# First low-rank block of a macaron model: GpSimd's weight low parts one chunk a step behind VectorE's, the last three behind the last gate

### What does this kernel compute?

```python
def _L1_ffn_ref(x, U1, V1, U2, V2, b1, b2):
    P = jnp.einsum('bsh,hr->bsr', x, U1)          # 512 -> 128
    H = jnp.einsum('bsr,rf->bsf', P, V1) + b1     # 128 -> 2*1376
    gate, up = (H[..., :INTER], H[..., INTER:])
    act = jax.nn.silu(gate) * up
    Z = jnp.einsum('bsi,ir->bsr', act, U2)        # 1376 -> 128
    out = jnp.einsum('bsr,rh->bsh', Z, V2) + b2   # 128 -> 512
    return out
# x = x + 0.5 * _L1_ffn_ref(_layernorm(x), ...)
```

### What does the change do?

In the low-rank block, the 16 chunks were dealt out two a step in steps 9 to 11 and one a step in steps 12 to 21. Now each of steps 9 to 21 has one chunk (0 to 12), and step 22, the one behind the last gate, has the last three (13 to 15). This holds for ScalarE's high parts and GpSimd's low parts. GpSimd also waits, ahead of its chunk, until the low part of `h` of the same step is written. The attention stage behind waits at its start for the 12 chunks of the projections alone, and for all 16 only ahead of its output products.

```diff
--- before.py
+++ after.py
@@ -501,9 +501,10 @@
                 if not late:
                     return []
                 if self.layer:
-                    n = i - 9
-                    first = 2 * n if n <= 3 else n + 3
-                    return self.beside[first:first + (2 if n < 3 else 1)] if n >= 0 else []
+                    first = i - 9
+                    if first < 0:
+                        return []
+                    return self.beside[first:] if i == 2 * self.M else self.beside[first:first + 1]
                 per = -(-len(self.beside) // (2 * self.M))
                 return self.beside[i * per:(i + 1) * per]
 
@@ -845,6 +846,8 @@
                         st.split_lo_pool(pool, j, dst)
                     for n, t in self.ln_tiles(*self.at(i)) if self.layer else self.all_turns(i + 1):
                         ln_power(pool, n, t % 2)
+                    if self.layer and late:
+                        pool.wait_ge(f_lo, self.m0 + i)
                     for st, j, dst in late[ahead:]:
                         st.split_lo_pool(pool, j, dst)
 
@@ -1572,7 +1575,7 @@
 
         def b_tensor(pe):
             pe.wait_ge(f_mul, ffn1b.m0)
-            st_a1.ready(pe, A1_CHUNKS - 1)
+            st_a1.ready(pe, KC * 3 - 1)
             for i in range(5):
                 if i == 4:
                     pe.wait_ge(x_written, X4)
@@ -1620,6 +1623,7 @@
 
         def b_tensor_out(pe, b, tt, dst, part=WHOLE):
             if part[0] == 0:
+                st_a1.ready(pe, A1_CHUNKS - 1)
                 pe.wait_ge(b_o_lo, GR1 * (b + 1))
             for g in part:
                 w = (KC * 3 + g) * CH
```

### What does the profiler show before the change?

How to read it: one execution, slowest core, us unless ns; L and a number is a source line. 1 busy time by engine, 2 the same in 40 slices (tenths; PEclk the granted TensorE clock), 3 DMA queues, 4 the chain that set the end, 5 groups by cost and what they waited for, 6 DMA issues and landing times.

```text
span 1805.0 us, 32175 instructions
## 1 busy us (share of the span) xinstructions
PE 1741.9 (97%) x11116; PEld 1519.4 (84%) x11116; DVE 1098.3 (61%) x3305; ACT 1083.7 (60%) x3077; POOL 930.7 (52%) x1170
## 2 busy tenths in 40 slices
PE   7989999999999999999999999999999998899798
PEld 6779999999999999899899899989888776677567
DVE  6664565556456545645654664565566677888756
ACT  3355666566556656655765664566563263888964
POOL 5555545455544555554555554455542254877850
PEclk9999999999999999999999999999999999999999
DMA  4300021012001101200110120020011121000101
GB/s 150 108 24 7 14 64 36 1 41 65 7 18 59 36 1 48 65 1 19 59 36 1 48 65 1 19 72 23 1 59 59 42 66 41 1 2 2 37 12 47
DMA packets 35424, 65.79 MB, mean 36 GB/s; under 512 B 4032, under 2 KB 4672, under 8 KB 35264
## 3 DMA queue, kind: packets, MB, share of 16 engines
q1 hardware_dynamic: 35264, 63.73, 11.2%
HBM read 61.62 MB, written 2.10 MB: 35 GB/s over the span
## 4 chain that ended last, share of the span: by engine, by line
PE 74%; ACT 8%; DVE 8%; issue 6%; POOL 3%; DMA 0%; SPq 0%; DVEq 0%; POOLq 0%; ACTq 0%
PE bank L363 57%; PE bank L1102 6%; PE bank L1089 4%; PE bank L1104 3%; ACT s L1216 2%; ACT s L1739 2%; PE bank L1673 1%; DVE h L760 1%; PE bank L1644 1%; PE bank L1660 1%; DVE work L771 1%; DVE work L1321 1%; POOL h L838 1%; ACT h L683 1%; DVE x L1390 1%
## 5 line engine op out<-in xcount | busy, mean ns | idle before, releaser
L363 PE MATMUL bank<-W,oT 128*128 128x512 f32 x1632 | 432.1, 400 | 0.6 <-DVE x L1876 0.6
L1427 POOL TENSOR_TENSOR qk<-work,qk 128x512 fp32r<-128x512 f32 (+1 forms) x160 | 193.1, 1207 | 429.3 <-ACT qk L1207 429.3
L363 PEld LDWEIGHTS bank<-W,oT 128*128 128x128 f32 x1632 | 288.3, 189 | 48.5 <-DVE x L1876 1.1
L1223 ACT COPY pt<-bank 128x384 f32<-128x384 f32 x256 | 122.0, 477 | 322.7 <-PE bank L1089 322.0
L1419 POOL TENSOR_TENSOR work<-work,table 128x512 f32<-128x512 f32 (+1 forms) x160 | 191.3, 1195 | 133.7 <-ACT work L1202 133.7
L1216 ACT ACTIVATE s<-s,neg_max 128x128 f32<-128x128 f32 (+1 forms) x512 | 227.5, 445 | 50.1 <-DVE neg_max L1335 49.0
L363 PE MATMUL bank<-W,xnA 128*128 128x320 f32 (+1 forms) x1056 | 191.7, 336 | 2.8 <-DVE xnA L348 2.2
L1312 DVE TENSOR_TENSOR work<-bank,table 128x512 f32<-128x512 f32 (+1 forms) x160 | 102.0, 637 | 129.4 <-ACT work L1202 129.4
L363 PEld LDWEIGHTS bank<-W,xnA 128*128 128x128 f32 x1056 | 166.7, 189 | 15.9 <-DVE xnA L348 3.4
L363 PE MATMUL bank<-qk 128*128 128x256 f32 (+1 forms) x768 | 166.0, 351 | 0.9 <-POOL qk L1427 0.9
L1355 DVE COPY lvv<-bank 128x320 f32<-128x320 f32 x128 | 62.9, 491 | 169.6 <-PE bank L363 169.1
(11 more groups left out here) (111 smaller groups left out, 3499.6 us busy)
## 6 DMA issues: line engine op xcount, KB each, us to landing
raw<-in_weights SPq DMA_DIRECT2D x215, 256.0 KB, 2.7
x<-in_x SPq DMA_DIRECT2D x8, 256.0 KB, 5.6
out<-x SPq DMA_DIRECT2D x8, 256.0 KB, 2.1
row<-in_bias_rows SPq DMA_DIRECT2D x5, 256.0 KB, 2.9
table<-in_constants SPq DMA_DIRECT2D x4, 240.0 KB, 3.1
b_qk<-in_bias_rows SPq DMA_DIRECT2D x1, 512.0 KB, 3.7
b_val<-in_bias_rows SPq DMA_DIRECT2D x1, 256.0 KB, 2.8
table<-in_constants SPq DMA_DIRECT2D x1, 66.0 KB, 2.5
```

Source lines behind the costliest of these rows:

```text
L363: last = nc.tensor.matmul(out_ap, lhs(i), rhs(j), start=start and k == 0, stop=stop and k == 2)
L1223: nc.scalar.copy(pt0[:, k, :], bank[PT][:, 0:3 * P]).then_inc(a_pt, 1)
L1427: nc.gpsimd.tensor_tensor(lo, work[:, 2 + s, st.columns(what)], hi.bitcast(F32), ALU.subtract).then_inc(a_rope_lo, 1)
```

### What were the times without the change?

| what | value |
|---|---|
| median of 3 runs | 1808.23 us (1807.68 to 1809.49) |
| profiled execution | 1806.9 us, span 1805.0 us |
| TensorE busy | 1741.9 us (97%) |
| VectorE busy | 1098.3 us (61%) |
| ScalarE busy | 1083.7 us (60%) |
| GpSimd busy | 930.7 us (52%) |
| mean granted TensorE clock | 0.996 |
| share of the chain that ended last | PE 74%, ACT 8%, DVE 8%, issue 6%, POOL 3% |

### Did it help?

The kernel needs nearly the same time, 0.18% less.

| | before | after |
|---|---|---|
| median of 20 runs each | 1808.39 us | 1805.60 us |
| ratio of the two | | 0.9982 (95% interval 0.9976 to 0.9989) |
| span of the profiled execution | 1805.0 us | 1805.0 us |
| TensorE busy in it | 1741.9 us | 1739.7 us |
| TensorE's stretch through the rest of the block (below) | 46.22 us | 42.90 us |

By the ratio the kernel became 0.18% faster (0.11% to 0.24%, which is 2.0 to 4.3 us of 1808); the two medians lie 2.79 us apart. The 20 runs of before hold two of over 6000 us, which the ratio leaves out.

A forecast was written before the change was run, and what follows sets the result against it. TensorE was taken to bound the stage, at 2.04 us a step. The terms 1.75 + 1.7 - 0.25 gave 3.2 us saved (0.18%), for 1805.0 us, with a range of 1802.8 to 1807.8 us.

The forecast's parts named there:

- The one-chunk deal: Low-rank block: with one chunk a step, GpSimd's backlog of five subtractions in a row (7.54 us) would not arise.
- the wait would rarely bind: From step 12 on, GpSimd's new wait rarely holds it, since ScalarE's cast comes behind VectorE's low part anyway; no size given.
- read this from durations alone: Steps 12 and 13: VectorE's low parts, 1.80 and 1.76 us instead of 0.68, seem to stand until a GpSimd subtraction ends.
- The first output tile: Step 13: low part ends at about 1467.9 us, TensorE resumes at about 1468.5 instead of 1470.26, 1.75 us saved.
- The clock: Ten matmuls behind step 13's gap: 3.98 us, at full clock 2.27; a gap of about 1 us keeps it, 1.7 saved.
- ScalarE's three casts behind the last gate: Step 22: the casts (1.7 us) fit into ScalarE's 1.78 us of idle time; 0 to 0.4 us lost, 0.25 in the sum.
- the idle time brings the clock down: Step 13: clock 0.61 right behind the 2.58 us gap; about 1 us should not do that, as 1.23 us later did not.
- later collisions stay: From step 12 on the deal is as before, so later collisions remain; no size given.

### Why was the prediction right: one long wait and the half clock behind it?

**The cause.** Before the change GpSimd got two weight chunks a step in steps 9 to 11 and ran five subtractions of 128x512 in a row, 7.54 us. VectorE's low parts of `h` (a subtraction for the hidden tile `h`, once a step) in steps 12 and 13 each stood until a running subtraction ended, 1.80 and 1.76 us for an operation of 0.68. Each step takes the lateness of the one ahead of it, so the low-rank part for the first output tile came 1.83 us later than with the new deal. TensorE stood idle for 2.58 us. Its granted clock then fell: it was 0.61 and 0.54 in the two windows of 2 us behind, the lower of its two levels (1.2 GHz) for most of them. With the new deal the low parts take 0.75 and 0.94 us, the idle time is 0.77 us, and the clock stays at 1.00. TensorE's stretch from the low-rank product of the second half (step 9) to the first projection matmul of the attention is 3.32 us shorter, 46.22 to 42.90 us, and the kernel 0.18% faster (0.11% to 0.24%).

**Which part of the change does it.** The one-chunk deal does, as forecast. Without the new wait the kernel is as fast (0.9980 of before, interval 0.9972 to 0.9989, stretch 42.71 us); with the wait alone it is as slow as before (1.0003, interval 0.9994 to 1.0012, stretch 46.34 us). The forecast said that the wait would rarely bind. In the trace after, it ended 0.63, 0.63 and 0.76 us of GpSimd's idle time in steps 19, 21 and 22, all behind the first output tile. TensorE's later wait for the last four chunks was not tried alone. It can't have mattered at its old place: GpSimd's last subtraction ended at 1500.39 us, and the projection began at 1502.35.

**Is it GpSimd?** The forecast read this from durations alone. With GpSimd's first seven subtractions cut to 64 of 512 columns and everything else as before, the low parts took 0.69 us, the idle time 0.41 us and the stretch 42.47 us, although ScalarE still made its casts in twos. Loads are no rival either: in the kernel before, ScalarE waited 0.26 us for one, and was then idle for 1.05 us until VectorE's product of step 13.

The new deal doesn't keep the two engines apart. A low part of `h` that began while a subtraction ran ended 0.55 us behind it. In the trace after, the subtraction of step 11 ended at 1467.90 us and the low part at 1468.45, the next ones at 1470.19 and 1470.74. With the wait alone they ended at 1471.08 and 1471.63. What the deal changes is how much of the subtraction is still to come when the low part begins: 0.20 and 0.39 us of it. In the kernel before, the subtraction had begun only 0.05 us ahead of each low part, which gave the 1.80 and 1.76 us.

The Trainium skill, "SBUF — State Buffer", section "Who interferes with whom", says that a VectorE instruction with two inputs in SBUF contends with a GpSimd instruction that reads SBUF. The trace agrees: where the low part reads `work` and `h`, both in SBUF, it took up to 1.8 us instead of 0.68. VectorE's low-rank part, with one of its two inputs in PSUM, took 0.68 us from 1470.82 us on, while a GpSimd subtraction ran from 1470.73 to 1472.03 (in the kernel before with TensorE's gap filled by unused matmuls).

**The sum, term by term.** The first output tile was forecast 1.75 us earlier; it came 1.83 us earlier. The clock was forecast to give back 1.7 us on the ten matmuls behind the gap; it gave 1.54, since they take 2.44 us and not the 2.27 of a bare count. A loss of 0.25 us was set for ScalarE's three casts behind the last gate; they fitted in, and the rest of the stretch differs by 0.05 us. In all 3.32 us against 3.2; the small misses partly cancel.

**The clock's share.** That the idle time brings the clock down was an inference from one place. With eight matmuls that nobody reads put in the gap of the kernel before, and its end unmoved, the clock stayed at 1.00 and the ten matmuls took 2.41 us. In the two traces with a long gap here (2.58 and 2.69 us) the clock fell; in the four with 0.41 to 0.81 us it did not. The Trainium skill, "TensorE: Matmul & The Clock Gate", section "What's actually happening", says that the gate follows how busy TensorE has been recently; the pair with the long and the filled gap agrees (idle time 2.58 and 0.81 us, clock 0.54 and 1.00).

But a long gap doesn't always bring the clock down. In the attention stage TensorE has a gap of 2.60 us in every profiled execution. In the kernel before the clock stayed at 1.00 behind it; in the run with the filled gap it was 0.50 (first pair before, second pair that run):

```profile
1703.19 0.86 PE L1660 MATMUL bank<-pt,vz 128*32 128x256 f32 x16 [2.60 <-ACT pt L1732]
...
1704.00:1706.00 2.00, 1.73 (x26) 1.16 (x22) 0.99 (x3) 2.00 (x8) 1.48 (x3) 1.00 0.00 0
```

```profile
1703.14 1.51 PE L1664 MATMUL bank<-pt,vz 128*32 128x256 f32 x16 [2.60 <-ACT pt L1736]
...
1704.00:1706.00 2.00, 2.00 (x28) 1.14 (x20) 0.90 (x2) 1.65 (x6) 1.49 (x3) 0.50 0.00 0
```

So the 1.83 us of the output tile and the 1.54 us of the clock are not on the same footing. The second is lost only in an execution in which the clock falls at this place. It fell in both profiled ones with the long gap; how often it does in the others is open, and with it how much of the forecast's 1.7 us was luck. The whole-kernel times can't settle it: the gain of 2.0 to 4.3 us goes with the tile's 1.83 us and anything from a small share of the clock's 1.54 up to all of it, and the filled gap's ratio (0.9995, interval 0.9986 to 1.0004) can't resolve 1.5 us.

**What stays.** The forecast that later collisions stay held too. The timeline after, up to steps 17 and 19 (GpSimd's `rstd` of the layer norm, its second subtraction behind it, then VectorE's low part of `h`):

```profile
1479.04 0.93 POOL L328 TENSOR_TENSOR rstd<-var_eps,table 128x1 f32<-128x1 f32 x1 [3.08 <-DVE var_eps L316]
...
1481.40 1.28 POOL L272 TENSOR_TENSOR W<-raw,W 128x512 fp32r<-128x512 f32 x1 [0.17 <-POOL W L272]
...
1481.44 1.79 DVE L761 TENSOR_TENSOR h<-work,h 128x512 fp32r<-128x512 f32 x1
...
1485.09 0.93 POOL L328 TENSOR_TENSOR rstd<-var_eps,table 128x1 f32<-128x1 f32 x1 [2.41 <-DVE var_eps L316]
...
1487.44 1.28 POOL L272 TENSOR_TENSOR W<-raw,W 128x512 fp32r<-128x512 f32 x1 [0.17 <-POOL W L272]
...
1487.48 1.79 DVE L761 TENSOR_TENSOR h<-work,h 128x512 fp32r<-128x512 f32 x1
```

In both steps the two start within 0.04 us of each other, with GpSimd ahead. VectorE's ends 0.55 us behind GpSimd's each time: 1481.44 + 1.79 against 1481.40 + 1.28. GpSimd falls behind in the step two earlier (15 and 17): its program has `rstd` ahead of the chunk, and it stands idle for 3.08 and 2.41 us until VectorE has the variance. Then it does two chunks in a row, and the second meets the next low part. The new wait looks at the low part of the chunk's own step, written by then, and can't prevent it.

### What carries over to other kernels?

Deal out side work evenly to an engine that slows the critical one when both work at once: a backlog carries on into later steps and meets their critical operations too. Read the duration of the critical operation itself, step by step; where it doubles without any listed wait, look at what its neighbours were doing. Count a TensorE gap once for its length, and as a separate term, with a chance of its own, for the matmuls behind it at a lower clock. And compare a stretch with fixed ends inside the trace when the gain is of the size of the spread between runs.

### What did the runs show of the hardware?

The length of a gap did not by itself decide whether the clock fell. At the place of the change it fell behind 2.58 us (0.61 and 0.54 in the windows behind it) and behind 2.69 us in the run with the wait alone (0.53 and 0.62, ten matmuls at 3.90 us). It did not behind 0.41, 0.66, 0.77 and 0.81 us there, nor behind 1.23 us near the end of the block in the kernel before (1.00 in the windows from 1494 to 1498 us). But gaps of one length went both ways in the same six traces. Behind one of 1.78 us, ahead of 12 matmuls at about 114 us, the clock stayed at 1.00 in two (before and filled gap) and fell in four. Behind the one of 2.60 us in the attention stage it stayed at 1.00 in three (before, after, the deal alone) and fell in three.

A VectorE subtraction with both inputs in SBUF, begun while GpSimd's 128x512 subtraction ran, ended 0.55 us behind it, whether it had begun early in it (1.78 and 1.79 us in all) or late (0.75 us).

An order put by a semaphore didn't keep the two engines apart: with the wait alone, GpSimd was behind with its chunks, found the low part that it had to wait for long written, and began 0.03 us ahead of the next one, for which VectorE took 1.78 us instead of 0.68.
